# Dequantizing the last layer's 4-bit weights in the middle stage and passing them through DRAM

**Profile.** One profiled execution on the slowest core, in us unless ns is written; L12 is line 12 of the kernel. 1 busy time (PEld: TensorE's weight loads), 2 busy tenths in 40 slices (PEclk: granted clock), 3 DMA queues, 4 the chain that ended last, 5 costly groups with the idle time before them and its releaser, 6 DMA issues.

```text
span 1767.8 us, 27718 instructions
## 1 busy us (share of the span) xinstructions
PE 1550.7 (88%) x10841; PEld 757.2 (43%) x10841; DVE 1156.7 (65%) x2025; ACT 977.8 (55%) x1745; POOL 553.8 (31%) x393
## 2 busy tenths in 40 slices
PE   3587777996999999999999999999999969745896
PEld 1245444443343444444444444444444434433332
DVE  6979999667764555555555555555555522787897
ACT  3557776342995655655656656556556422272342
POOL 0267775001774212322222223123222100361332
PEclk9888897997999999999999999999999989865999
DMA  6834442671230322313223222233122243100241
GB/s 213 287 108 120 123 121 92 212 237 48 72 102 25 51 52 67 72 48 72 48 49 72 60 61 48 49 72 72 49 48 50 47 150 101 54 1 14 77 117 59
DMA packets 194383, 151.31 MB, mean 86 GB/s; under 512 B 143132, under 2 KB 147356, under 8 KB 191820
## 3 DMA queue, kind: packets, MB, share of 16 engines
q1 hardware_dynamic: 193724, 148.48, 31.2%
q10 hardware_dynamic: 528, 1.05, 0.2%
HBM read 114.89 MB, written 1.05 MB: 66 GB/s over the span
## 4 chain that ended last, share of the span: by engine, by line
PE 68%; DVE 18%; issue 4%; ACT 3%; DMA 3%; POOL 3%; SPq 0%; DVEq 0%; ACTq 0%; POOLq 0%
PE bank L522 20%; PE bank L524 20%; PE bank L523 20%; PE bank L766 5%; DVE area L1029 2%; DMA area<-in_ctx 1%; DVE area L1078 1%; DVE Ql L1503 1%; DVE Ql L1114 1%; PE bank L751 1%; POOL area L1994 1%; DVE area L1071 1%; PE bank L506 1%; DVE area L1068 1%; DVE xn L969 1%
## 5 line engine op out<-in xcount | busy, mean ns | idle before, releaser
L522 PE MATMUL bank<-area 128*128 128x512 f16 (+3 forms) x1792 | 492.7, 309 | 7.1 <-DVE area L1106 2.7
L523 PE MATMUL bank<-area 128*128 128x512 f16 (+3 forms) x1792 | 494.6, 308 | 0.0
L524 PE MATMUL bank<-area 128*128 128x512 f16 (+3 forms) x1792 | 494.6, 308 | 0.0
L2043 POOL TENSOR_TENSOR area<-area 128x512 f16<-128x512 f32 x128 | 148.3, 1158 | 614.2 <-ACT area L1779 614.2
L522 PEld LDWEIGHTS bank<-area 128*128 128x128 f16 (+1 forms) x1792 | 164.3, 97 | 162.9 <-issue 42.7
L524 PEld LDWEIGHTS bank<-area 128*128 128x128 f16 (+1 forms) x1792 | 164.3, 98 | 121.6 <-issue 1.3
L523 PEld LDWEIGHTS bank<-area 128*128 128x128 f16 (+1 forms) x1792 | 164.5, 98 | 111.1 <-issue 1.1
L1281 DVE SCALAR_TENSOR_TENSOR area<-bank,area 128x512 f16<-128x512 f32 x128 | 88.6, 692 | 184.8 <-ACT area L1784 184.8
L1784 ACT ACTIVATE area<-bank 128x512 f16<-128x512 f32 x128 | 76.4, 597 | 237.0 <-PE bank L524 234.7
L1278 DVE SCALAR_TENSOR_TENSOR area<-bank,area 128x512 f16<-128x512 f32 x128 | 88.6, 692 | 181.3 <-ACT area L1780 181.3
L1778 ACT ACTIVATE area<-bank 128x512 f16<-128x512 f32 x128 | 79.9, 624 | 114.7 <-PE bank L524 114.7
(11 more groups left out here) (246 smaller groups left out, 3033.3 us busy)
## 6 DMA issues: line engine op xcount, KB each, us to landing
area<-in_ctx SPq DMA_DIRECT2D x16, 1024.0 KB, 8.9
xn<-in_ctxT SPq DMA_DIRECT2D x16, 1024.0 KB, 4.9
Qh<-in_g_q SPq DMA_DIRECT2D x33, 256.0 KB, 2.6
area<-in_qw_q SPq DMA_DIRECT2D x32, 256.0 KB, 2.8
area<-in_scales_q SPq DMA_DIRECT2D x32, 256.0 KB, 3.5
area<-in_qw_o SPq DMA_DIRECT2D x32, 256.0 KB, 3.9
area<-in_scales_o SPq DMA_DIRECT2D x32, 256.0 KB, 5.3
area<-in_Wq SPq DMA_DIRECT2D x32, 256.0 KB, 2.7
```

The costliest lines, as they stand in the source:

```text
L522: nc.tensor.matmul(ps, lh, rh, start=first, stop=False)
L523: nc.tensor.matmul(ps, lh, rl, start=False, stop=False)
L524: return nc.tensor.matmul(ps, ll, rh, start=False, stop=last)
L2043: pool.tensor_tensor(ksql[:, j, :], ksq[j % 2], ksqh[:, j, :], ALU.subtract).then_inc(s["q_sql"], 1)
```

**Starting point.**

- median of three runs: 1769.11 us
- the profiled execution's own time: 1769.63 us
- its span: 1767.8 us
- PE busy: 1550.7 us (88%)
- DVE busy: 1156.7 us (65%)
- ACT busy: 977.8 us (55%)
- POOL busy: 553.8 us (31%)
- chain that ended last: PE 68%, DVE 18%, issue 4%, ACT 3%, DMA 3%, POOL 3%
- mean traffic of the DMA engines: 86 GB/s

**Task.**

```python
x = x + L0_xattn(layernorm(x), ctx)
x = x + L0_attn(layernorm(x))
x = x + L0_ffn(layernorm(x))
x = x + L1_xattn(layernorm(x), ctx, mask)   # 32 heads, 8 key/value heads of 128, ctx 16 x 512 x 512
x = x + L1_attn(layernorm(x))
x = x + L1_ffn(layernorm(x))

def L1_ffn(x):                               # hidden 512, inner 1376, groups of 128 rows
    Wg, Wu, Wd = dequant(gate), dequant(up), dequant(down)
    gate, up = x @ Wg, x @ Wu
    return ((gate * sigmoid(gate) * up) @ Wd).astype(float16)

def dequant(qweight, scales, zeros):         # row k, column n, group g = k // 128
    q = qweight[k // 8, n] >> (k % 8 * 4) & 15
    z = zeros[g, n // 8] >> (n % 8 * 4) & 15
    return q * scales[g, n] - (z + 1) * scales[g, n]
```

**Patch.** All 33 weight blocks are dequantized while the middle stage runs, about one in each half-batch. VectorE makes three operations for each (take out the bits, scale and subtract the zero points, multiply by the scales), ScalarE the high half, GpSimd the low half, and SyncE stores the pair of halves (256 KB) in a DRAM buffer, g_pairs. One set of buffers is used for all blocks, so the load of the next block follows the low half of the one before. The zero points are made once, in the stage of the queries, stored in DRAM and spread over the partitions by the load. The last stage reads the pairs of halves back through a ring of six blocks, and TensorE waits for the load only; the other engines' steps of the dequantization and the zero-point matmuls are gone from it.

```diff
+        graw = view(512, I32)
+        gf = graw.bitcast(F32)
+        gs16 = view(512, F16)
+        gz16 = view(512, F16)
+        gpair = view(1024, F16)
+        gh16, gl16 = gpair[:, 0:512], gpair[:, 512:1024]
+        gzx, gzc = graw, gh16
+        gzp = view(64, I32)
+        sh8 = view(8, I32)
+        shp = view(1, I32)
+        fifteen = view(1, I32)
...
+        half_q = Qh[:].rearrange("p h b s -> p (h b s)")[:, B * D:]
+        gring = [half_q[:, i * 1024:(i + 1) * 1024] for i in range(NR)]
+        gring_loaded = raw_loaded[2:6] + ow_loaded[0:2]
...
+            for dst, n in ((fifteen, "g_fifteen"), (shp, "g_shp"), (sh8, "g_sh8"), (gzp[0:NG, :], "g_z")):
+                sp.dma_start(dst, A[n]).then_inc(s["f_loaded"], 16)
...
+            def load_packed(m):
+                one = lambda v: v.rearrange("p (o n) -> p o n", o=1)
+                if m > 0:
+                    sp.wait_ge(s["w_low"], NKV * NU + 1 + m)
+                    sp.dma_start(A["g_pairs"][:, m - 1:m, :], one(gpair)).then_inc(g_stored, 16)
+                if m < NG:
+                    sp.dma_start(one(graw), A["g_q"][:, m:m + 1, :]).then_inc(raw_loaded[0], 16)
+                    sp.dma_start(one(gs16), A["g_s"][m:m + 1, :].partition_broadcast(P)).then_inc(raw_loaded[0], 16)
+                    sp.dma_start(one(gz16), A["g_zrows"][m:m + 1, :].partition_broadcast(P)).then_inc(raw_loaded[0], 16)
+
+            sp.wait_ge(s["g_zc"], 1)
+            sp.dma_start(A["g_zrows"], gzc[0:NG, :]).then_inc(gz_stored, 16)
             load_ctx(1)
+            sp.wait_ge(gz_stored, USED + 16)
+            load_packed(0)
+            load_packed(1)
             load_ctx(2)
+            load_packed(2)
             turn_probs(0)
+            load_packed(3)
             for b in range(1, B - 2):
                 turn_probs(b * 2 - 1)
                 load_ctx(b + 2)
+                load_packed(2 * b + 2)
                 turn_probs(b * 2)
+                load_packed(2 * b + 3)
             turn_probs(2 * B - 5)
+            load_packed(2 * B - 2)
             turn_probs(2 * B - 4)
+            load_packed(2 * B - 1)
...
-            def load_g(m, q):
-
-                if not isinstance(m, int) or m >= 6:
-                    sp.wait_ge(s["w_full"], NKV * NU + m - 5)
-                one = lambda v: v.rearrange("p (o n) -> p o n", o=1)
-                sp.dma_start(one(graw[q]), A["g_q"][:, bass.ds(m, 1), :]).then_inc(raw_loaded[q], 16)
-                sp.dma_start(one(gsc[q]), A["g_s"][bass.ds(m, 1), :].partition_broadcast(P)).then_inc(raw_loaded[q], 16)
...
+            sp.wait_ge(g_stored, USED + 16 * NG)
+
+            for m in range(NG):
+                if m >= NR:
+                    sp.wait_ge(s["g_used"], m - NR + 1)
+                sp.dma_start(gring[m % NR].rearrange("p (o n) -> p o n", o=1), A["g_pairs"][:, m:m + 1, :]).then_inc(gring_loaded[m % NR], 16)
...
-            def zero_points(m, z):
-
-                if later(m, 2):
-                    pe.wait_ge(s["g_diff"], m - 1)
-                nc.tensor.matmul(bank[2 + z][:], ident16[0:NG, bass.ds(m, 1)].to_broadcast([NG, P]), gzc[0:NG, :], start=True, stop=True).then_inc(s["g_zb"], 1)
-            pe.wait_ge(s["g_zc"], 2)
-            zero_points(0, 0)
-            zero_points(1, 1)
...
             def gstep(m, i, o, kind, f):
-                q = o % 6
-                if live(m + 2):
-                    zero_points(m + 2, o % 2)
-                pe.wait_ge(s["w_low"], NKV * NU + 1 + m + 1)
-                h, lo = gwh[q % 3], gwl[q % 3]
+                pe.wait_ge(gring_loaded[m % NR], USED + 16 * (m // NR + 1))
+                h, lo = gring[m % NR][:, 0:512], gring[m % NR][:, 512:1024]
...
+                if hq == 3:
+                    ve.wait_ge(s["f_loaded"], 240 + 64)
+                    ve.tensor_tensor(gzx[0:NG].rearrange("p (m j) -> p m j", j=8), gzp[0:NG].rearrange("p (m o) -> p m o", o=1).to_broadcast([NG, 64, 8]), sh8[0:NG].rearrange("p (o j) -> p o j", o=1).to_broadcast([NG, 64, 8]), ALU.logical_shift_right).then_inc(s["g_znib"], 1)
+                if hq == 4:
+                    ve.wait_ge(s["g_znib"], 1)
+                    ve.tensor_scalar(gzx[0:NG], gzx[0:NG], 15, None, ALU.bitwise_and).then_inc(s["g_znib"], 1)
+                if hq == 5:
+                    ve.wait_ge(s["g_znib"], 2)
+                    ve.tensor_scalar(gzc[0:NG], gzx[0:NG], 1.0, WS, ALU.add, ALU.mult).then_inc(s["g_zc"], 1)
...
+            def packed_step(m, k):
+                if k == 0:
+                    ve.wait_ge(raw_loaded[0], USED + 48 * (m + 1))
+                    ve.scalar_tensor_tensor(out=graw, in0=graw, scalar=shp[:, 0:1], in1=fifteen.to_broadcast([P, 512]), op0=ALU.logical_shift_right, op1=ALU.bitwise_and).then_inc(s["g_nib"], 1)
+                elif k == 1:
+                    ve.wait_ge(s["g_nib"], m + 1)
+                    ve.scalar_tensor_tensor(out=gf, in0=graw, scalar=WS, in1=gz16, op0=ALU.mult, op1=ALU.subtract).then_inc(s["g_diff"], 1)
+                else:
+                    ve.wait_ge(s["g_diff"], m + 1)
+                    ve.tensor_tensor(gf, gf, gs16, ALU.mult).then_inc(s["w_full"], 1)
...
+                        if e == 0 and u < 3:
+                            packed_step(0, u)
+                        if e == 0 and u == 7:
+                            for k in range(3):
+                                packed_step(1, k)
+                        if e > 0 and 4 <= u < 7:
+                            packed_step(e + 1, u - 4)
...
-            ve.wait_ge(s["f_loaded"], 320 + 64)
-            ve.tensor_copy(ident16, ident[:, 0:ident16.shape[1]]).then_inc(s["g_zc"], 1)
-            ve.tensor_tensor(gzx[0:NG].rearrange("p (m j) -> p m j", j=8), gzp[0:NG].rearrange("p (m o) -> p m o", o=1).to_broadcast([NG, 64, 8]), sh8[0:NG].rearrange("p (o j) -> p o j", o=1).to_broadcast([NG, 64, 8]), ALU.logical_shift_right).then_inc(s["g_zsh"], 1)
-            ve.wait_ge(s["g_zsh"], FILLS + 1)
-            ve.tensor_scalar(gzx[0:NG], gzx[0:NG], 15, None, ALU.bitwise_and).then_inc(s["g_znib"], 1)
-            ve.wait_ge(s["g_znib"], 1)
-            ve.tensor_scalar(gzc[0:NG], gzx[0:NG], 1.0, 1.0, ALU.add, ALU.mult).then_inc(s["g_zc"], 1)
-
-            def gnib(m, q, uses):
-                ve.wait_ge(raw_loaded[q], uses * 32 + 32 + 32 * NKV)
-                ve.scalar_tensor_tensor(out=graw[q], in0=graw[q], scalar=shp[:, 0:1], in1=fifteen.to_broadcast([P, 512]), op0=ALU.logical_shift_right, op1=ALU.bitwise_and).then_inc(s["g_nib"], 1)
-
-            def gdiff(m, q, uses):
-                ve.wait_ge(s["g_nib"], m + 1)
-                ve.wait_ge(s["g_zb"], m + 1)
-                ve.tensor_tensor(grawf[q], graw[q], bank[2 + q % 2][:], ALU.subtract).then_inc(s["g_diff"], 1)
-
-            def gweight(m, q, uses):
-                ve.wait_ge(s["g_scaled"], m + 1)
-                ve.wait_ge(s["g_diff"], m + 1)
-                ve.tensor_tensor(gw[q % 3], grawf[q], gw[q % 3], ALU.mult).then_inc(s["w_full"], 1)
-            gnib(0, 0, 0)
-            gdiff(0, 0, 0)
-            gnib(1, 1, 0)
-            gweight(0, 0, 0)
-            gdiff(1, 1, 0)
-            gnib(2, 2, 0)
-            gweight(1, 1, 0)
...
-                if live(m + 2):
-                    gdiff(*ahead(m, i, o, 2))
-                if live(m + 3):
-                    gnib(*ahead(m, i, o, 3))
-                if live(m + 2):
-                    gweight(*ahead(m, i, o, 2))
...
+            def packed_high(m):
+                act.wait_ge(s["w_full"], NKV * NU + m + 1)
+                if m > 0:
+                    act.wait_ge(g_stored, USED + 16 * m)
+                else:
+                    act.wait_ge(gz_stored, USED + 16)
+                nc.scalar.activation(gh16, gf, ACT.Copy).then_inc(s["w_high"], 1)
...
+                        if e == 0 and u == 3:
+                            packed_high(0)
+                        if u == 7:
+                            packed_high(e + 1)
...
-            def gscale(m, q, uses):
-                act.wait_ge(raw_loaded[q], uses * 32 + 32 + 32 * NKV)
-                if later(m, 3):
-                    act.wait_ge(s["w_low"], NKV * NU + 1 + m - 2)
-                nc.scalar.activation(gw[q % 3], gsc[q], ACT.Copy, scale=WS).then_inc(s["g_scaled"], 1)
-
-            def ghigh(m, q, uses):
-                act.wait_ge(s["w_full"], NKV * NU + m + 1)
-                if later(m, 3):
-                    act.wait_ge(s["g_used"], m - 2)
-                nc.scalar.activation(gwh[q % 3], gw[q % 3], ACT.Copy).then_inc(s["w_high"], 1)
-            for m in range(3):
-                gscale(m, m, 0)
-            ghigh(0, 0, 0)
...
+            def packed_low(m):
+                pool.wait_ge(s["w_high"], NKV * NU + 1 + m + 1)
+                pool.tensor_tensor(gl16, gf, gh16, ALU.subtract).then_inc(s["w_low"], 1)
+
             def batch(b, par, more):
                 squares(2 * b)
+                if b == 0:
+                    packed_low(0)
```

(61 more changed lines are left out.)

**Outcome.** New time over old: 0.9845, so faster.

The kernel after takes 1743.97 us (median of 4 runs, 1742.74 to 1745.78), the kernel before on the same chip 1770.61 us (4 runs). The ratio is 0.9845, 95% interval 0.9829 to 0.9861: about 27 us less. The profiled execution took 1743.23 us, its span is 1741.4 us.

A forecast was written before the change was run, and what follows sets the result against it. It took TensorE as the limit of the middle stage and VectorE of the last, where TensorE would become the limit. Sum: 1769 - 23 (last stage) - 3 (zero-point preparation) + 1 (middle stage) = 1744 us, range 1737 to 1754.

The forecast's parts named there:

- 25 us, reduced to 23, for the last stage: Last stage: 33 blocks x (3.34 - 2.59) = 25 us less; first and last blocks give less, so 23.
- The price of a block: Last stage: a block falls from 3.34 us to 2.59, 12 matmuls starting 0.215 us apart, with TensorE the new limit.
- the 2 us taken off for the ends: Last stage: the first and last blocks give less, so 25 us was lowered to 23.
- 3 us for the zero-point preparation: Before the attention output projection: TensorE's 3.0 us idle and 1.0 us of zero-point matmuls go, counted as 3 us less.
- 1 us for the middle stage: Middle stage: added dequantization costs 1 us in all, as TensorE keeps its lead and three engines idle over 40%.
- The cost on VectorE: Middle stage: moved dequantization adds 2.6 us of VectorE to each of 32 half-batches of about 26 us.
- The way to a slower time: Middle stage: packed loads or VectorE steps hold TensorE each half-batch, 32 x 1.2 = 38 us, ending at 1782; slower 0.04.
- the 2.63 us of three VectorE operations for a block: Last stage: three VectorE dequantization operations take 1.03 + 0.93 + 0.68 = 2.63 us of a block's 3.34, and are removed.

**Why the prediction was right.**

**The main cause.** The last stage was limited by VectorE's throughput, and most of what it was slower than TensorE was time in which VectorE was held by GpSimd: 1.87 us of a round of three blocks. With the dequantization gone from this stage, TensorE's own matmuls set the round of three blocks: 7.77 us instead of 10.04. What shows it is the reverse: with all the dequantization work of VectorE, ScalarE and GpSimd put back there on spare buffers, in the old order and with TensorE waiting for none of it, the round was 10.04 us again, and the ten rounds took 93.88 us, against 93.89 before the change and 75.11 after it. The kernel took 1770.65 us against 1769.96 for the kernel before; that the two are so close is in part chance, as 4.7 us of a later start stand in it in place of the zero-point preparation, which stayed out.

**25 us, reduced to 23, for the last stage.** The prediction took VectorE as the limit there, since it was busy 74.6 of 80.2 us, and 12 matmuls 0.215 us apart as what would be left for a block, 2.59 us instead of 3.34. Measured: three blocks in 7.77 us, or 2.59 each, and 22.6 us for the stage: 3.2 up to the first inner block, 18.8 over the ten rounds that follow, 0.6 after the last. The last round before the end was only 6.34 us long in the kernel before, as no block was left to dequantize, but 7.77 after, and the first of the ten was short in both (7.23 and 5.18 us). So they give 2.05 + 8 x 2.27 - 1.43 = 18.8 us and not 22.7. The 3.2 us at the start make up for most of that; 1.2 of them are zero-point matmuls, by the run without them (15.59 us from the last update of x to the first low half of an inner block, against 16.78). The price of a block was worked out and held; the 2 us taken off for the ends were a guess, and that they fit is luck.

**3 us for the zero-point preparation.** It was 1 us more: 4.2 us at its place, 3.8 us by the starts of the first update of x, where other small differences of the two executions are in it. The prediction had 3.0 us idle and 1.0 us of matmuls in front of it and counted 3. TensorE had waited for four small VectorE operations and made two matmuls before the attention output projection; now it starts it right behind the transposes.

```profile
1623.83 1.94 PE L520 MATMUL bank<-ident,xn 128*128 128x128 f32 x8 [0.65 <-DVE xTl L988]
...
1625.56 0.63 PE L536 MATMUL bank<-area,xTh 128*128 128x512 f16 x1
```

These two rows of the timeline of the kernel after show the transposes and, 1.7 us after their start, the projection. Before, 4.9 us lay between the transposes (1623.07) and the two zero-point matmuls (1628.01), and the projection began at 1628.97, 5.9 us after the start of the transposes. In both kernels the first matmuls of the projection are 0.43 us apart (12 before, 10 after) and the next 0.215, so the earlier start cost nothing in clock.

**1 us for the middle stage.** The prediction held that TensorE keeps its lead because all other engines have over 40% idle there. Measured: 0. The same instructions at the start and at the end of the stage are both 0.33 us later than before, 849.75 us apart in either kernel, and without any dequantization the kernel took 1742.09 us (ratio 0.9849, the kernel after 0.9845). The cost on VectorE was underrated: 3.3 us for a half-batch in the mean (0.75 + 1.87 + 0.68) and not 2.6. The middle operation takes 0.68 us in one half-batch and 3.31 in the next, 14 times of 31, as GpSimd holds it there. TensorE was not held by it; VectorE still has 266 of 820 us idle.

**The way to a slower time** that the prediction named, packed loads between the transposes and VectorE steps ahead of the softmax holding TensorE in each half-batch, did not happen: TensorE is busy 820 of 820 us with the same 6042 matmuls.

**What the prediction did not see.** It took the 2.63 us of three VectorE operations for a block as their own cost. 0.5 us of it in the mean, and 0.62 in the full rounds, was the hold by GpSimd: without GpSimd's subtraction the three took 0.75 + 0.69 + 0.69 = 2.1 us and the kernel 1761.47 us. The sum was right all the same, as it took the means of the rows, with the hold in them, and the change removes both. The gain of 2.27 us in the round can be split. In a round of the kernel before, three operations are held: the multiplication for 1.64 us instead of 0.68, two extractions for 1.33 and 1.06 instead of 0.74, together 1.87 us. Without them VectorE needs 10.04 - 1.87 = 8.17 us, which is what was measured with its three operations alone put back; TensorE needs 7.77. So 1.87 us are the hold and 0.40 VectorE's own work. By runs, the round goes down like this. Without GpSimd it is 9.05 us, and TensorE with its zero-point matmuls is the limit. With VectorE's three operations alone put back into the kernel after (no GpSimd, no zero points) it is 8.17 us, and the kernel took 1750.20 us. With nothing of it, 7.77 us. Leaving out only the zero-point matmuls leaves the round at 10.04 us (1767.33 us against 1768.92).

**What to carry to other kernels.**

Work that does not depend on the data in front of it (here weights) can be moved out of a stage where its engine is the limit into one where another engine is busy all the time; 3.3 us of VectorE in each 26 us cost nothing here, and the round trip through DRAM (256 KB stored in 2.0 us, read back in 2.7, six blocks ahead) never made TensorE wait. Compute the new round from the next limit and not from what is removed: 2.63 us of VectorE for a block went, 0.75 us came. To learn whether an engine's throughput or a chain is the limit, put its work back on spare buffers that nobody waits for, with the other engines' work that runs beside it: VectorE's alone gave back a third of the gain, all of it the whole. Compare the rounds there, not only the times: work put back also moves the start and the end.

**What the runs showed of the hardware.**

In these traces a VectorE operation with two SBUF operands that meets a running GpSimd operation does not slow down in proportion: it ends about 0.55 us after GpSimd's operation does, as if it had run only then. VectorE and GpSimd in the timeline of the kernel before:

```profile
1690.65 1.64 DVE L1503 TENSOR_TENSOR Ql<-Qh,Ql 128x512 f32<-128x512 f32 x1
...
1692.82 0.67 DVE L1498 TENSOR_TENSOR Qh<-Qh,bank 128x512 f32<-128x512 int32 x1
1693.41 1.33 DVE L1493 SCALAR_TENSOR_TENSOR Qh<-Qh,area 128x512 int32<-128x512 int32 x1
...
1697.85 1.06 DVE L1493 SCALAR_TENSOR_TENSOR Qh<-Qh,area 128x512 int32<-128x512 int32 x1
```

```profile
1690.21 1.53 POOL L2077 TENSOR_TENSOR Ql<-Ql 128x512 f16<-128x512 f32 x1 [1.89 <-ACT Ql L1929]
1693.03 1.16 POOL L2077 TENSOR_TENSOR Ql<-Ql 128x512 f16<-128x512 f32 x1 [1.29 <-ACT Ql L1929]
1697.20 1.16 POOL L2077 TENSOR_TENSOR Ql<-Ql 128x512 f16<-128x512 f32 x1 [3.01 <-ACT Ql L1929]
```

GpSimd ends at 1691.74, 1694.19 and 1698.36, VectorE's three operations with both operands in SBUF at 1692.29, 1694.74 and 1698.91, 0.55 us later each time. The operation with an operand in PSUM (L1498) overlaps GpSimd and keeps its 0.67 us. The first GpSimd operation, which began while VectorE's extraction was running, is itself 0.37 us longer than the second. The longest holds are in the middle stage of the kernel after, where GpSimd works 4.12 us at once; first VectorE, then GpSimd:

```profile
723.07 3.31 DVE L1291 SCALAR_TENSOR_TENSOR area<-area 128x512 f32<-128x512 int32 x1
```

```profile
721.72 4.12 POOL L2009 TENSOR_TENSOR area<-xn,area 128x2048 f16<-128x2048 f32 x1 [1.80 <-ACT area L1748]
```

VectorE ends at 726.38, GpSimd at 725.84: 0.54 us again, for an operation that takes 0.68 us alone. All 14 holds of this line between 560 and 1400 us are so, 0.54 to 0.56 us. The Trainium skill, "GPSIMD Engine Reference", section "1. Specifications", says that GpSimd shares its SBUF interfaces with VectorE and that they contend when VectorE's instruction has two SBUF inputs; the rows agree, and show that the hold lasts until the GpSimd operation is over. So a short VectorE operation beside a long GpSimd one costs what is left of the long one, and the same work can cost 0.68 or 3.31 us by when it starts.
